# A selective scan and two snake convolutions on one core: the order of ScalarE's and TensorE's work within a slot of the scan

**Profile.** The page is one execution under the profiler, slowest core; times in us unless marked ns, Lnnn a source line. Parts: engine busy times, 40 slices in busy tenths (PEclk is TensorE's granted clock), DMA queues, the critical chain, the costliest instruction groups (busy, mean ns, idle before and its releaser), DMA issues. The chain is left out here.

```text
span 9593.2 us, 80831 instructions
## 1 busy us (share of the span) xinstructions
PE 7734.7 (81%) x23088; PEld 4121.4 (43%) x23088; DVE 6147.5 (64%) x6399; ACT 4362.4 (45%) x5283; POOL 5113.1 (53%) x2758
## 2 busy tenths in 40 slices
PE   6777777799777777779977777777997777777799
PEld 3444444344344444434434444443443444444344
DVE  5777777743577777774257777777425777777741
ACT  5555555212555555521255555552125555555122
POOL 5777777100577777710057777771005877877000
PEclk7777778999788877899978877889997888888999
DMA  0000000000000000000000000000000000000000
GB/s 9 3 3 2 2 3 0 32 9 13 9 3 3 2 2 3 0 32 9 15 7 3 3 2 2 3 0 32 9 15 7 4 2 2 3 2 0 32 8 18
DMA packets 30885, 75.05 MB, mean 8 GB/s; under 512 B 3024, under 2 KB 20312, under 8 KB 28632
## 3 DMA queue, kind: packets, MB, share of 16 engines
q1 hardware_dynamic: 30680, 72.72, 2.1%
HBM read 55.94 MB, written 16.78 MB: 8 GB/s over the span
## 5 line engine op out<-in xcount | busy, mean ns | idle before, releaser
L539 PE MATMUL p_y<-arena,ident 128*128 128x256 f32 x8192 | 2523.6, 461 | 74.1 <-POOL arena L403 74.1
L529 PE MATMUL p_dec<-amat,arena 32*128 32x512 f32 x4096 | 1489.9, 811 | 1028.4 <-ACT arena L904 1027.3
L539 PEld LDWEIGHTS p_y<-arena,ident 128*128 128x128 f32 x8192 | 1817.8, 233 | 1064.6 <-issue 715.1
L403 POOL TENSOR_TENSOR arena<-arena 128x1024 f32<-128x1024 f32 x1024 | 1925.5, 1913 | 53.4 <-DVE arena L1292 43.6
L410 POOL TENSOR_TENSOR arena<-arena 128x1024 f32<-128x1024 f32 x1024 | 1924.2, 1914 | 0.0
L419 POOL TENSOR_TENSOR arena<-arena 128x1024 f32<-128x1024 f32 x512 | 1205.9, 2361 | 949.3 <-ACT arena L934 922.0
L904 ACT ACTIVATE arena<-p_dec 128x1024 f32<-128x1024 f32 x1024 | 1047.8, 1023 | 980.6 <-PE p_dec L529 965.6
L424 POOL TENSOR_TENSOR arena<-arena 128x64 f32<-128x64 f32 x64 | 20.7, 323 | 2200.5 <-ACT arena L880 2200.5
L529 PEld LDWEIGHTS p_dec<-amat,arena 32*128 32x128 f32 x4096 | 377.8, 225 | 1723.6 <-ACT arena L904 1474.8
L1268 DVE TENSOR_TENSOR p_du<-arena,p_du 128x1024 f32<-128x1024 f32 x256 | 314.6, 1229 | 797.8 <-ACT arena L920 797.0
L1464 DVE TENSOR_TENSOR arena<-arena,img 128x512 f32<-128x512 f32 x64 | 44.1, 692 | 735.8 <-ACT arena L1090 735.8
(11 more groups left out here) (167 smaller groups left out, 12542.7 us busy)
## 6 DMA issues: line engine op xcount, KB each, us to landing
xt<-in_x SPq DMA_DIRECT2D x64, 256.0 KB, 2.8
arena<-in_x SPq DMA_DIRECT2D x4, 4096.0 KB, 19.9
out<-arena SPq DMA_DIRECT2D x32, 512.0 KB, 2.7
arena<-in_block SPq DMA_DIRECT2D x4, 3280.0 KB, 10.6
arena<-in_block SPq DMA_DIRECT2D x4, 1920.0 KB, 7.2
c_off<-in_off SPq DMA_DIRECT2D x1, 288.0 KB
w_in_x<-in_W_in_x SPq DMA_DIRECT2D x1, 128.0 KB
w_in_z<-in_W_in_z SPq DMA_DIRECT2D x1, 128.0 KB
```

The lines of the kernel that those rows point to most:

```text
L403: tt(part, part, c_rep, ALU.mult).then_inc(w_ready, 1)
L529: i = mm(p_dec[:, n, :], delta[buf][ch, h, at:at + PX], amat[ch, h, :, :], start=True, stop=True)
L539: i = mm(yh, ident[:], hs[:, par, :, n * D:(n + 1) * D], start=n == 0, stop=n == N - 1)
```

**Timings so far.**

| | before |
|---|---|
| median of three runs (lowest to highest) | 9618.82 us (9601.15 to 9646.82) |
| the profiled execution, its time and span | 9595.04 us, 9593.2 us |
| PE busy | 7734.7 us (81%) |
| DVE busy | 6147.5 us (64%) |
| POOL busy | 5113.1 us (53%) |
| ACT busy | 4362.4 us (45%) |
| mean granted clock of TensorE | 0.846 |
| granted clock, DVE busy in 2600 to 3900 us (scan) | 0.80, 956.72 us of 1300 |
| granted clock, DVE busy in 4100 to 4800 us (blocks) | 0.97, 326.48 us of 700 |

**Reference program.**

```python
xz = xf @ W_in
xp, z = (xz[..., :DIN], xz[..., DIN:])
xs = jnp.concatenate([xp, xp[:, ::-1]], axis=0)
x_dbl = xs @ W_x                      # dts (2), B (16), C (16)
dts = dts @ W_dt + b_dt
A = -jnp.exp(A_logs)
delta = jax.nn.softplus(dts + b_dt)
def step(hst, inp):
    d_t, u_t, B_t, C_t = inp
    dA = jnp.exp(d_t[:, :, None] * A)
    hst = dA * hst + (d_t * u_t)[:, :, None] * B_t[:, None, :]
    y_t = jnp.einsum('bdn,bn->bd', hst, C_t)
    return (hst, y_t)
_, ys = lax.scan(step, h0, scan_in)
ys = jnp.swapaxes(ys, 0, 1) + xs * Ds
y = y1 + y2[:, ::-1]
y = y * jax.nn.gelu(z, approximate=False)
y = y @ W_out
# then a group norm over each image, the residual, and two snake convolution blocks
```

**Change tried.** ScalarE's slot now runs keep 1, exponentials 0, keep 2, exponentials 1, keep 3, exponentials 2, late copy 3, exponentials 3, late copy 2, first inputs, and then whatever the slot evicts of p_misc and p_y, softplus included. TensorE's slot now runs a round of the next slot's exponents and a quarter of the former slot's sums in turn, four times, and then all products that go through p_misc. GpSimd's and VectorE's programs are as they were. The operations are the same; their order on the two engines is what differs.

```diff
@@ TensorE, slot(T, v)
-                if ahead:
-                    exponents(T, v + 1, *following(T, v), 0)
-                    exponents(T, v + 1, *following(T, v), 1)
-                if v == 0 and not T.last:
-                    pe.wait_ge(x_in[nb], T.at(8, 16 if nb else 24))
-                    inner(T, nb, 0)
                 if behind:
                     before_sums(T, v)
-                    sums(T, v, 0)
-                if v == 0 and not T.last:
-                    inner(T, nb, 1)
+                for r in range(4):
+                    if ahead:
+                        exponents(T, v + 1, *following(T, v), r)
+                    if behind:
+                        sums(T, v, r)
                 if v == 1 and not T.first:
                     outputs(T)
-                if v == 2 and not T.last:
-                    b_and_c(T, nb)
-                if ahead:
-                    exponents(T, v + 1, *following(T, v), 2)
-                if behind:
-                    sums(T, v, 1)
-                if v == 0 and not T.last:
-                    step_sizes(T, nb)
-                if v == 1 and not T.last:
-                    step_sizes_out(T, 1)
-                if ahead:
-                    exponents(T, v + 1, *following(T, v), 3)
-                if behind:
-                    sums(T, v, 2)
-                    sums(T, v, 3)
                 if not T.last:
                     if v == 0:
+                        pe.wait_ge(x_in[nb], T.at(8, 16 if nb else 24))
+                        inner(T, nb, 0)
+                        inner(T, nb, 1)
+                        step_sizes(T, nb)
                         step_sizes_out(T, 0)
+                    if v == 1:
+                        step_sizes_out(T, 1)
                     if v == 2:
+                        b_and_c(T, nb)
                         pe.wait_ge(delta_ok, T.at(1, 2))
                         turn_du(T, 0)
                         turn_du(T, 1)
@@ ScalarE, slot(T, v)
+                for p in range(1, 4):
+                    keep(T, v, p)
+                    if ahead:
+                        exponents(T, v + 1, p - 1)
+                keep_late(T, v, 3)
                 if ahead:
-                    exponents(T, v + 1, 0)
-                    exponents(T, v + 1, 1)
-                keep(T, v, 1)
-                if v == 0 and not T.last:
-                    inner(T, nb, 0)
+                    exponents(T, v + 1, 3)
+                keep_late(T, v, 2)
+                if ahead:
+                    first_inputs(T, v + 1)
                 if v == 1 and not T.first:
                     outputs(T)
-                keep(T, v, 2)
-                if v == 0 and not T.last:
-                    inner(T, nb, 1)
-                if v == 1 and not T.last:
-                    soft_in(T, nb, 1)
-                if v == 2 and not T.last:
-                    b_and_c(T, nb)
-                keep(T, v, 3)
-                if v == 0 and not T.last:
-                    step_sizes(T)
-                if ahead:
-                    exponents(T, v + 1, 2)
-                if v != 2:
-                    keep_late(T, v, 3)
-                if ahead:
-                    exponents(T, v + 1, 3)
+                if not T.last:
+                    if v == 0:
+                        inner(T, nb, 0)
+                        inner(T, nb, 1)
+                        step_sizes(T)
+                        soft_in(T, nb, 0)
+                    if v == 1:
+                        soft_in(T, nb, 1)
+                        softplus(T, 1)
+                    if v == 2:
+                        b_and_c(T, nb)
                 if v == 2 or v == 0 and not T.first:
                     sums_out(T, v)
-                if v == 2:
-                    keep_late(T, v, 3)
-                    if not T.last:
+                if not T.last:
+                    if v == 2:
                         turn_du(T, nb, 0)
-                keep_late(T, v, 2)
-                if v == 0 and not T.last:
-                    soft_in(T, nb, 0)
-                if ahead:
-                    first_inputs(T, v + 1)
-                if not T.last:
-                    if v == 1:
-                        softplus(T, 1)
-                    if v == 2:
                         turn_du(T, nb, 1)
```

**Forecast.** VectorE's chain of 14 serial operations sets each scan slot's floor, 17.6 us, with waits above it. Terms -4.8 + 4.5 + 0.3 + 4.0 = +4.0 us a tile, times 64 = +256 us: predicted 9,870 us, between 9,690 and 10,030.

**Outcome.** New time over old: 0.9597, so faster.

| | before | after |
|---|---|---|
| median (lowest to highest) | 9610.33 us (9601.15 to 9646.82) | 9229.31 us (9225.27 to 9234.36) |
| ratio, 95% interval | | 0.9597 (0.957 to 0.9624) |
| span of the profiled execution | 9593.2 us | 9230.9 us |
| PE busy | 7734.7 us | 7688.2 us |
| DVE busy | 6147.5 us | 6158.4 us |

The kernel became 4% faster. The engines do the same work in nearly the same busy time at nearly the same clock; what went is waiting. The convolution blocks did not move (from the start of the second image's last chain to the start of the third's first, 763.9 us before and 765.4 us after), so all of it is in the scan.

A forecast was written before the change was run, and what follows sets the result against it.

The forecast's parts named there:

- a wait behind one round per copy comes in its place: Scan's kept copies: the wait behind two exponentials goes, one TensorE round per copy replaces it; slot 3 stays about 19.7 us.
- the first kept copy is as late as before: Slot 2: softplus still ends some 9 us into it, so the first kept copy comes no earlier.
- Slot 1, forecast -4.8 us: Slot 1 loses the copies' waits for outputs and step sizes: about 20.3 us, 4.8 less.
- Slot 3, forecast +0.3 us: Slot 3 stays at about 19.7 us, counted as +0.3, as one wait kind replaces another.
- Slot 0, forecast +4.0 us: Slot 0: evictions in a row delay the gate to 12 us after the copies end: 31.4 us, 4.0 more.
- 2.9 us from a product to the next: Slot 0's eviction row: p_misc product with eviction takes 2.6 us, 0.3 us more until TensorE starts the next.
- Slot 2, forecast +4.5 us: Slot 2: work behind the first inputs takes about 7 us, before mostly done earlier: 36.0 us, 4.5 more.
- The strongest way to the other side: Slots 0 and 2 end evictions beside VectorE's chain, halving losses: tile 0.3 us shorter, 9,600 us; within 0.5% chance 0.08.

**Why the prediction was wrong.**

The main cause of the 4%: ScalarE's order of kept copies and exponentials and TensorE's order of rounds and sums were brought into step around p_dec, the one buffer between them: kept copies and exponentials take turns on ScalarE, rounds and quarters of the sums on TensorE. That part alone, with the evictions left between the copies, took 9,090.85 us where the kernel before took 9,615.45, and TensorE's idle time ahead of its rounds fell from 1,027 to 53 us. VectorE's chain, which sets the length of a slot, waited 861 us for ScalarE's copies in it and 1,369 before. The other part, the evictions behind, costs: 139 us on top of the alternation (9,229.31 us) and 284 us alone (9,886.90 against 9,602.78).

The step of the prediction that failed is what it gave for this alternation. It held that the wait behind two exponentials goes, "but a wait behind one round per copy comes in its place", so that slot 3 gains nothing, and that in slot 2 "the first kept copy is as late as before". Measured with the evictions left in place, the alternation takes 8.2 us off a tile: 3.5 in slot 0, 0.5 in slot 1, 2.3 in slot 2 and 1.8 in slot 3. The evictions moved behind on top of it change slots 0 to 3 by +3.2, -4.6, +4.0 and 0.0 us, 2.6 more in all. The prediction's +4.0, -4.8, +4.5 and +0.3 for the whole change come near the second part alone.

It has to be both engines. With the alternation on ScalarE alone, on the kernel before, the kernel took 10,236.58 us; with ScalarE's undone in the changed kernel 10,236.13 us; with TensorE's undone in it 9,903.54 us. Each engine works in order. A round waits until ScalarE has emptied p_dec, and ScalarE's exponential waits for the round; where one engine has other work between two of them and the other has not, one waits with work behind it that it could do. The old orders were nearly in step as well, two exponentials and two rounds at the head, but the kept copies stood behind both: the operation that waits for the first of them started 8.8, 6.2, 11.6 and 6.9 us into slots 0 to 3, and 5.1, 5.0, 6.0 and 5.0 with the alternation alone.

Point by point, by slots, means of one image's tiles 3 to 16:

- *Slot 1, forecast -4.8 us, measured -5.2.* Right: outputs and step sizes had stood between the kept copies, and with the evictions behind alone slot 1 already becomes 3.7 us shorter.
- *Slot 3, forecast +0.3 us, measured -1.8.* The wait behind one round per copy did not come. It was argued that each kept copy would wait for a round as the first had. The slot now takes 17.6 us, the chain's own time with no wait in it. In the trace of the changed kernel (2743 to 2750 us) a round took 1.13 us, and its exponential began 1.17 to 1.34 us after the round began. TensorE is at its next round every 3.0 us while the chain wants a kept copy every 2.5, and the first copy is taken before any exponential, so that the lag of half a microsecond a copy never reaches VectorE. In slot 0, where a table load of 1.28 us stands ahead of the first exponential, such waits do come: 0.64, 1.03 and 0.41 us in one tile.
- *Slot 0, forecast +4.0 us, measured -0.3.* Errors of size. The row of evictions was there, and the gate does wait 8.3 us for it. But the prediction took 2.9 us from a product to the next, of which its rows show 2.62; after the change it is 1.8 us between inner products and step sizes, and 2.6 us behind the step sizes. The rows that it used were of a moment in which ScalarE was busy with a kept copy, in the timeline of the kernel before:

```profile
2786.57 1.02 ACT L904 ACTIVATE arena<-p_dec 128x1024 f32<-128x1024 f32 x1 [1.30 <-PE p_dec L529]
...
2787.49 1.02 ACT L920 ACTIVATE arena<-p_du 128x1024 f32<-128x1024 f32 x1
```

  The eviction at 2788.39 began when that copy ended, not when its product (at 2786.37) was ready; the wait that it shows belongs to the old order. So the gate ended 9.9 us after the first inputs and not 12, and these ended 18.6 us into the slot and not 19.6. And the slot that was read as the one before took 27.4 us, where the mean of the slots 0 of that image is 28.2, and of the other three 26.8 to 29.8.
- *Slot 2, forecast +4.5 us, measured +1.7 (+2.2 without the last tile).* The same round trip: the gate ends 5.9 us behind the first inputs, not 7. And "the first kept copy is as late as before" was wrong. Softplus does not "still" end some 9 us into the slot: on ScalarE it ended 4.9 us into it before, and a table load of 1.28 us and two exponentials stood between it and the copy. After the change it ends at 8.6 us, but nothing stands between them, and the operation that waits for the copy starts 9.7 us into the slot and not 11.6.

The sum of the forecast terms is +4.0 us a tile, the measured one is -5.6. Of the difference of 9.6 us, 4.3 are slot 0, 2.8 slot 2, 2.1 slot 3 and 0.4 slot 1. The strongest way to the other side was named with 9,600 us: it kept slot 1's gain and halved the losses, and did not see that the waits in slots 3 and 2 could go. The range of 9,690 to 10,030 us left that way out, and its losses rested on round trips from one mis-read pair of rows.

What stays open: TensorE's alternation alone was not run with the evictions between the copies; with them behind it took 10,236.13 us, where neither engine alternating took 9,886.90 us. The granted clock moved between these kernels too: 0.846 before and 0.85 after the change, but 0.863 with both engines alternating and the evictions left between the copies, and 0.821 to 0.839 in the three kernels with one engine alternating. In the changed kernel a round took 2.07 us where the granted clock was 0.50 and 1.13 us where it was 1.00, so part of those kernels' gain or loss can be the clock; no run separates it. The 4% of the change itself is at nearly one clock. How the loss with one engine alone comes about is shown in part. With ScalarE's half alone on the kernel before, TensorE was idle ahead of its rounds for 1,682 us, from 1,027, and VectorE waited 1,896 us for the three later copies, from 572. With the evictions behind, the same half took TensorE's idle time from 1,097 to 1,565 us and cost nothing (9,903.54 and 9,886.90 us), so that idle time is no measure of the loss by itself. With TensorE's half alone it hardly moved (1,146 us), and the loss shows as VectorE's wait for the first kept copy, 1,403 us and 1,075: the exponential ahead of that copy needs the second round, which then stands behind a quarter of the sums.

**What to carry to other kernels.**

Where two in-order engines hand work through one buffer, the order on one is only good or bad against the order on the other: write both as one list in step, with each engine's own work between the handovers, and change both at once. A trial of one engine's half alone, here a loss of 6%, says nothing of the whole. Put what the slowest chain waits for ahead of what nobody waits for yet, but leave the row of small products through one buffer spread out: in one block at the end it is a chain of its own, 1.8 to 2.6 us a link here. Before a round trip is taken from a timeline, look at what its second engine did until it began; and take a slot's length as a mean over many slots, not from one.

**What the runs showed of the hardware that was not expected.**

VectorE slows down beside GpSimd in two operations of softplus. With the alternation and the evictions between the copies, softplus' VectorE part comes earlier and falls beside GpSimd's inputs. A timeline of that kernel:

```profile
2674.96 7.97 POOL L410 TENSOR_TENSOR arena<-arena 128x1024 f32<-128x1024 f32 x4
2675.20 1.23 DVE L1271 TENSOR_TENSOR p_du<-arena,p_du 128x1024 f32<-128x1024 f32 x1
...
2679.59 1.57 DVE L1208 TENSOR_SCALAR arena<-arena 128x1024 f32<-128x1024 f32 x1
2681.08 2.92 DVE L1209 SCALAR_TENSOR_TENSOR arena<-arena 128x1024 f32<-128x1024 f32 x1
2683.93 1.21 DVE L1212 SCALAR_TENSOR_TENSOR arena<-arena 128x1024 f32<-128x1024 f32 x1
```

L1208 and L1209 take 686 and 1,218 ns on average in the kernel before and 1,515 and 2,820 ns here, some 2.4 us a tile; GpSimd's four operations take 7.97 us and not 7.51. In the kernel before GpSimd was idle beside the same two operations (2743.84 to 2754.92 us in its trace). L1271, with one operand in PSUM, keeps its 1.23 us beside the same GpSimd work, and L1212, after GpSimd's end, has its 1.21 us. The Trainium skill, "GPSIMD Engine Reference", section Specifications, states that GpSimd's SBUF interfaces are shared with VectorE, with contention for VectorE instructions in a 2-port mode or with two SBUF inputs. The runs agree for L1209, which has two SBUF inputs, and for L1271, which has one and is not slowed. L1208 has one input and is slowed; whether it runs in such a mode no run here tells.
